# Vision-tower kernel: second-layer products with high and low weights of the last four units issued as one of 512 columns

### Which function is being tuned?

```python
h = _L0_tok_ref(x, ...)                       # patch embedding, 64 x 16 tokens x 256
h = h + _L0_attn_ref(_layernorm(h), ...)      # 16 heads of 16, rms norm, causal softmax
h = h + _L0_ffn_ref(_layernorm(h), ...)

def _L0_ffn_ref(x, W1, b1, W2, b2, Wu, bu):   # 4 experts, 256 -> 1024 -> 256
    u = jax.nn.sigmoid(jnp.einsum('bsd,do->bso', x, Wu) + bu)[..., 0]
    k = jnp.clip(jnp.ceil(u * n_exp), 1, n_exp).astype(jnp.int32)
    h = jax.nn.relu(jnp.einsum('bsd,edf->bsef', x, W1) + b1)
    y = jnp.einsum('bsef,efd->bsed', h, W2) + b2
    for i in range(1, n_exp + 1):
        e_idx = (s_idx + i - 1) % n_exp
        y_i = jnp.take_along_axis(y, e_idx[None, :, None, None], axis=2)[:, :, 0, :]
        out = out + jnp.where(k >= i, u / i, 0.0)[..., None] * y_i
    return out
```

### What does the change do?

In the last four units (6 to 9) the high-by-high and high-by-low products of the second layer become one product of 512 columns: the two halves of W2 now lie side by side in memory. Each group's sums take a whole PSUM bank, high half and low half, and `mix` adds the two halves in two VectorE operations, the second behind a semaphore of the first (`link`). The last group of the last unit stays as it was. The hidden blocks keep two banks to the end, where they had four from unit 6 on. The orders of the engines are unchanged. The diff, cut to its core:

```diff
-L2_BANKS = [(1,), (3,), (1,), (3,), (1, 3), (4, 5), (1, 3), (4, 5), (1, 3), (4, 5, 6, 7)]
-FREE_FROM = 6
+PAIRED_FROM = 6
+L2_BANKS = [(1,), (3,), (1,), (3,), (1, 3), (4, 5), (1, 3, 6, 7), (4, 5, 1, 3), (6, 7, 4, 5), (1, 3, 6, 7)]
...
-        w2h = [sb(f"w2h{i}", [P, FC, D], F32R) for i in range(2)]
-        w2l = [sb(f"w2l{i}", [P, FC, D], F32R) for i in range(2)]
+        w2b = [sb(f"w2b{i}", [P, FC, 2, D], F32R) for i in range(2)]
...
         def hidden_bank(k):
-            return bank[2 * (k % 2)] if k < FREE_FROM * FC else bank[(0, 2, 6, 7)[k % 4]]
+            return bank[2 * (k % 2)]
...
+        def l2_pair(n, j):
+            return bank[L2_BANKS[n][j]]
+
+        def paired(n, j):
+            return n >= PAIRED_FROM and not (n == LAST and j == len(UNITS[n][1]) - 1)
...
-                if 2 <= k < FREE_FROM * FC + 2:
+                if k >= 2:
                     pe.wait_ge(hid_ready, k - 1)
-                elif k >= FREE_FROM * FC + 4:
-                    pe.wait_ge(hid_ready, k - 3)
...
-                    first = f == 0 and (j % 2 == 0 or n == LAST)
+                    first = f == 0 and (j % 2 == 0 or n >= PAIRED_FROM)
                     if first and sums_taken(n, i):
                         pe.wait_ge(acc_ready, sums_taken(n, i))
...
-                    mm(o, hid_h[:, f, t], w2h[load % 2][:, f, :], first, False, False)
-                    mm(o, hid_h[:, f, t], w2l[load % 2][:, f, :], False, False, False)
-                    r = mm(o, hid_l[:, f, t], w2h[load % 2][:, f, :], False, f == FC - 1, False)
+                    w = w2b[load % 2][:, f, :, :]
+                    if paired(n, j):
+                        mm(l2_pair(n, j), hid_h[:, f, t], w.rearrange("p a d -> p (a d)"), first, False, False)
+                    else:
+                        mm(o, hid_h[:, f, t], w[:, 0, :], first, False, False)
+                        mm(o, hid_h[:, f, t], w[:, 1, :], False, False, False)
+                    r = mm(o, hid_l[:, f, t], w[:, 0, :], False, f == FC - 1, False)
...
             def mix(n, half=None):
...
-                    if j % 2 == 0 or n == LAST:
+                    if j % 2 == 0 or n >= PAIRED_FROM:
                         dve.wait_ge(l2_done, banks_before(n) + l2_bank(n, j) + 1)
+                    if paired(n, j):
+                        link(dve.scalar_tensor_tensor(acc[:, g, :], l2_pair(n, j)[:, D:2 * D], wmix[:, g, e:e + 1],
+                                                      acc[:, g, :], ALU.mult, ALU.add))
                     r = dve.scalar_tensor_tensor(acc[:, g, :], l2_sums(n, j), wmix[:, g, e:e + 1], acc[:, g, :],
                                                  ALU.mult, ALU.add)
```

More of the change, by code:

```diff
@@ L275, in wait_values, with halves, raw_quarter, wslots @@
                 eng.wait_ge(v_spread[g % 2], 64 * ((g - SPREAD_FROM) // 2 + 1))
-        def wslots(m):
+        def halves(t):
+            return t.rearrange("p (a b) -> p a b", a=2)
+        def raw_quarter(i):
+            return halves(raw[:, i % RAW, :])
+        def wslots(m, q):
             s = (m // 2) % 2
-            hi, lo = ((w2h, w2l) if m % 2 else (w1h, w1l))
-            return (hi[s][:, :, :].rearrange("p a b -> p (a b)"), lo[s][:, :, :].rearrange("p a b -> p (a b)"))
+            if m % 2:
+                return w2b[s][:, 2 * q:2 * q + 2, 0, :], w2b[s][:, 2 * q:2 * q + 2, 1, :]
+            c, f = q // 2, slice((q % 2) * 512, (q % 2 + 1) * 512)
+            return halves(w1h[s][:, c, f]), halves(w1l[s][:, c, f])
         def wait_slot_free(eng, m):
@@ L298, in l2_bank @@
         def l2_bank(n, j):
-            return j if n == LAST else j // 2
+            return j if n >= PAIRED_FROM else j // 2
         def l2_sums(n, j):
             b = bank[L2_BANKS[n][l2_bank(n, j)]]
-            return b[:, 0:D] if n == LAST else b[:, (j % 2) * D:(j % 2 + 1) * D]
+            return b[:, 0:D] if n >= PAIRED_FROM else b[:, (j % 2) * D:(j % 2 + 1) * D]
+        def l2_pair(n, j):
+            return bank[L2_BANKS[n][j]]
+        def paired(n, j):
+            return n >= PAIRED_FROM and not (n == LAST and j == len(UNITS[n][1]) - 1)
         def sums_taken(n, i):
@@ L542, in layer2 @@
                     o = l2_sums(n, j)
-                    mm(o, hid_h[:, f, t], w2h[load % 2][:, f, :], first, False, False)
-                    mm(o, hid_h[:, f, t], w2l[load % 2][:, f, :], False, False, False)
-                    r = mm(o, hid_l[:, f, t], w2h[load % 2][:, f, :], False, f == FC - 1, False)
-                    if f == FC - 1 and (j % 2 or n == LAST):
+                    w = w2b[load % 2][:, f, :, :]
[5 more added lines that the diff above has]
+                    r = mm(o, hid_l[:, f, t], w[:, 0, :], False, f == FC - 1, False)
+                    if f == FC - 1 and (j % 2 or n >= PAIRED_FROM):
                         r.then_inc(l2_done, 1)
@@ L657, in split_hi @@
                     act.wait_ge(wh_ready, i)
-                act.activation(wslots(m)[0][:, q * 512:(q + 1) * 512], raw[:, i % RAW, :], ACT.Copy).then_inc(wh_ready, 1)
+                act.activation(wslots(m, q)[0], raw_quarter(i), ACT.Copy).then_inc(wh_ready, 1)
             def hidden(n, fc):
@@ L742, in split_hi @@
                     pool.wait_ge(wh_ready, i)
-                pool.tensor_copy(wslots(m)[0][:, q * 512:(q + 1) * 512], raw[:, i % RAW, :]).then_inc(wh_ready, 1)
+                pool.tensor_copy(wslots(m, q)[0], raw_quarter(i)).then_inc(wh_ready, 1)
             def split_lo(m, q):
                 i = 4 * m + q
-                hi, lo = wslots(m)
-                f = slice(q * 512, (q + 1) * 512)
+                hi, lo = wslots(m, q)
                 pool.wait_ge(wh_ready, i + 1)
@@ L751, in split_lo @@
                     pool.wait_ge(wl_ready, i)
-                pool.tensor_tensor(lo[:, f], raw[:, i % RAW, :], hi[:, f].bitcast(F32), ALU.subtract).then_inc(wl_ready, 1)
+                pool.tensor_tensor(lo, raw_quarter(i), hi.bitcast(F32), ALU.subtract).then_inc(wl_ready, 1)
             pool.memset(vs[:, :, :, :, :, :, :].rearrange("p g c j i h d -> p (g c j i h d)"), 0.0).then_inc(pool_chain, 1)
@@ L930, in split_lo @@
                     dve.wait_ge(wl_ready, i)
-                dve.tensor_tensor(lo[:, f], raw[:, i % RAW, :], hi[:, f].bitcast(F32), ALU.subtract).then_inc(wl_ready, 1)
+                dve.tensor_tensor(lo, raw_quarter(i), hi.bitcast(F32), ALU.subtract).then_inc(wl_ready, 1)
             def hidden_lo(n, fc):
@@ L950, in bias, with mix @@
                 taken[1] += 1
-            def mix(n):
+            def mix(n, half=None):
                 e, groups, _ = UNITS[n]
@@ L958, in mix @@
                 for j, g in enumerate(groups):
-                    if j % 2 == 0 or n == LAST:
+                    if half is not None and j // 2 != half:
+                        continue
+                    if j % 2 == 0 or n >= PAIRED_FROM:
                         dve.wait_ge(l2_done, banks_before(n) + l2_bank(n, j) + 1)
+                    if paired(n, j):
+                        link(dve.scalar_tensor_tensor(acc[:, g, :], l2_pair(n, j)[:, D:2 * D], wmix[:, g, e:e + 1],
+                                                      acc[:, g, :], ALU.mult, ALU.add))
                     r = dve.scalar_tensor_tensor(acc[:, g, :], l2_sums(n, j), wmix[:, g, e:e + 1], acc[:, g, :],
                                                  ALU.mult, ALU.add)
-                    if j % 2 or n == LAST:
+                    if j % 2 or n >= PAIRED_FROM:
                         r.then_inc(acc_ready, 1)
-                taken[0] = banks_before(n + 1)
+                taken[0] = banks_before(n) + (2 if half == 0 else len(L2_BANKS[n]))
             dve.memset(vt[:, 0, :, :], 0.0).then_inc(scratch_ready, 1)
```

### What did one profiled run look like?

One profiled execution on the slowest core, in us unless ns is written; L12 is line 12 of the kernel. 1 busy time (PEld: TensorE's weight loads), 2 busy tenths in 40 slices (PEclk: granted clock), 3 DMA queues, 4 the chain that ended last, 5 costly groups with the idle time before them and its releaser, 6 DMA issues.

```text
span 249.9 us, 5265 instructions
## 1 busy us (share of the span) xinstructions
PE 244.0 (98%) x2050; PEld 221.1 (88%) x2050; DVE 170.2 (68%) x381; ACT 141.3 (57%) x277; POOL 79.2 (32%) x88
## 2 busy tenths in 40 slices
PE   8999998999999999999999999999999999999995
PEld 7878886999999999788898998999989998899995
DVE  0499989997898769999836899955326533522521
ACT  2449535996689765667964544458445544645400
POOL 3279888031000656771201100002006850800000
PEclk9999999999999999999999999999999999999999
DMA  7996754311021051345610000003100550000011
GB/s 237 367 299 223 249 153 105 70 48 41 0 31 15 3 167 27 104 130 81 174 41 0 4 0 0 3 0 120 52 0 4 166 168 0 3 0 0 0 45 42
DMA packets 26136, 19.81 MB, mean 79 GB/s; under 512 B 13808, under 2 KB 21632, under 8 KB 26112
## 3 DMA queue, kind: packets, MB, share of 16 engines
q1 hardware_dynamic: 26112, 19.48, 26.7%
HBM read 17.64 MB, written 1.05 MB: 75 GB/s over the span
## 4 chain that ended last, share of the span: by engine, by line
PE 88%; DVE 10%; issue 1%; POOL 0%; ACT 0%
PE psum L389 84%; DVE hid_l L936 2%; DVE nk L820 2%; DVE acc L880 1%; DVE nk L886 1%; PE psum L480 1%; DVE bnst L808 1%; PE psum L455 1%; PE psum L451 1%; PE psum L429 1%; DVE acc L961 1%; PE psum L498 1%; DVE nk L878 1%; POOL rstd L723 0%; DVE mv L809 0%
## 5 line engine op out<-in xcount | busy, mean ns | idle before, releaser
L936 DVE TENSOR_TENSOR hid_l<-hid,hid_h 128x512 fp32r<-128x512 f32 (+1 forms) x80 | 53.5, 680 | 46.6 <-ACT hid L671 46.3
L670 ACT ACTIVATE hid_h<-psum,keep_sb 128x512 fp32r<-128x512 f32 (+1 forms) x80 | 48.1, 601 | 64.9 <-PE psum L389 62.7
L389 PE MATMUL psum<-w2h,hid_h 128*128 128x256 f32 x256 | 72.9, 285 | 0.0
L389 PE MATMUL psum<-w2h,hid_l 128*128 128x256 f32 x256 | 72.4, 283 | 0.0
L389 PE MATMUL psum<-w2l,hid_h 128*128 128x256 f32 x256 | 72.4, 283 | 0.0
L389 PE MATMUL psum<-x2t_h,w1h 128*128 128x512 f32 (+1 forms) x160 | 58.0, 362 | 0.2 <-ACT hid L671 0.2
L389 PE MATMUL psum<-x2t_l,w1h 128*128 128x512 f32 (+1 forms) x160 | 56.0, 350 | 0.0
L389 PE MATMUL psum<-x2t_h,w1l 128*128 128x512 f32 (+1 forms) x160 | 55.5, 347 | 0.0
L389 PEld LDWEIGHTS psum<-w2h,hid_h 128*128 128x128 f32 x256 | 48.9, 191 | 2.1
L389 PEld LDWEIGHTS psum<-w2l,hid_h 128*128 128x128 f32 x256 | 48.9, 191 | 1.8
L389 PEld LDWEIGHTS psum<-w2h,hid_l 128*128 128x128 f32 x256 | 48.9, 191 | 0.0
(11 more groups left out here) (95 smaller groups left out, 287.6 us busy)
## 6 DMA issues: line engine op xcount, KB each, us to landing
raw<-w SPq DMA_DIRECT2D x48, 256.0 KB, 2.9
xt<-x_t SPq DMA_DIRECT2D x6, 384.0 KB, 5.1
head_sb<-head_t SPq DMA_DIRECT2D x3, 384.0 KB, 3.6
out<-acc SPq DMA_DIRECT2D x8, 128.0 KB, 2.1
vs<-vt SPq DMA_DIRECT2D x24, 32.0 KB, 2.1
b_sb<-b_rows SPq DMA_DIRECT2D x1, 512.0 KB, 5.9
head_sb<-x_t SPq DMA_DIRECT2D x1, 384.0 KB, 7.4
hid<-first SPq DMA_DIRECT2D x1, 256.0 KB, 4.4
```

The lines of the kernel that those rows point to most:

```text
L389: return pe.matmul(o, a, b, start=first, stop=last, skip_group_check=not group)
L670: act.activation(hid_h[:, fc, 0:width], ps, ACT.Relu, bias=b1)
L936: dve.tensor_tensor(hid_l[:, fc, 0:width], hid[:, k % HR, 0:width], hid_h[:, fc, 0:width].bitcast(F32), ALU.subtract).then_inc(hidl_ready, 1)
```

### How long did it take before?

| | |
|---|---|
| median of three runs | 252.26 us |
| profiled execution, its own time | 251.75 us |
| its span in the profile | 249.9 us |
| granted TensorE clock, mean | 1.00 of full speed (2.4 GHz) |
| TensorE matmul busy | 244.0 us (98%), 2050 instructions |
| VectorE busy | 170.2 us (68%) |
| ScalarE busy | 141.3 us (57%) |
| GpSimd busy | 79.2 us (32%) |
| chain that ended last | PE 88%, DVE 10% |
| its last pieces | 47.35 us of PE matmuls from 199.88 us on, then one `mix` operation of 0.48 us |

### What happened to the run time?

Run time stayed within half a per cent, up by 0.29%.

The changed kernel takes 252.55 us, the median of 22 runs (251.79 to 253.64), against 252.01 us in 22 runs of the kernel before (251.29 to 252.42). The ratio is 1.0029, with a 95% interval of 1.0019 to 1.0039: slower by about 0.7 us (the two medians differ by 0.54 us). The profiled execution took 253.5 us, with a span of 251.7 us at full granted clock.

The account below looks back on a forecast made before the run. The prediction took TensorE's issue time and its new waits alone to bound the changed stretch: 252.26 - 1.2 (joining) + 1.2 (last low part) + 0.3 (banks) = 252.5 us, no change, range 251.5 to 253.4 us.

Parts of the forecast that it names:

- a change within 0.3%: Whole kernel: time stays within 0.3% of before, chance 0.56; faster was given 0.14 and slower 0.30.
- That TensorE alone bounds the stretch, and that loads are hidden: From 199.88 us on: the chain is 47.35 us of TensorE matmuls without a gap, weight loads hidden, so joining saves little.
- The gain of joining: Units 6 to 9: a group's three products take 0.342 to 0.352 us instead of 0.36; 0.8 to 1.8 us saved, likeliest 1.2.
- The wait for the last low part: Last unit's first group, eighth block: TensorE wants the low part at 238.0 us, it ends at 239.2; new wait 1.2 us.
- The two waits for banks: Group 3 of units 7 and 8: the banks taken over come free 0.15 us late each, 0.3 us together.
- The strongest way to slower: Narrow products keep 0.120 us everywhere: only 0.8 us back against 1.5 us of waits, 253.0 us or a little over.
- The two hidden banks to the end, and the layout: Hidden blocks: their two banks have over 2 us to spare; the sum had no term for banks or layout.

### Why was the prediction nearly right, and where its sum was short?

Main cause of the outcome: joining the products gave back 0.97 us of TensorE's issue, and the doubled `mix` work on VectorE, at its old places in the order, made TensorE wait three times for 1.96 us together: 1.32 us for the low part of the last hidden block and 0.64 us for two PSUM banks, each taken away by a change of VectorE's order alone. The net of 1.0 us in the trace of the stretch is 0.7 us, 0.5 to 1.0, in the ratio of the runs, which is slower by 0.29%. With all three waits removed and the products joined, the kernel took 250.74 us against 251.84 us before, ratio 0.9964.

- **The forecast** was 252.5 us (its terms add up to 252.56), +0.3 us on the median known then, and a change within 0.3% as the likeliest case. The median came to 252.55 us. That the time was hit so closely is luck: before's median over more runs is 252.01 us, 0.25 us under the one the sum started from, and the change was about that much larger than forecast, 0.54 us by the medians and 0.7 us by the ratio. It is clear of the noise; whether it is under 0.3% the interval, 0.19% to 0.39%, doesn't settle.
- **That TensorE alone bounds the stretch, and that loads are hidden:** held. With all three waits gone its chain was one unbroken piece to the last `mix`. Joining took away 120 products and with them 120 weight loads of 0.19 us, 23 us of loads, and only 0.97 us came back: the loads had been covered.
- **The gain of joining:** forecast 1.2 us within 0.8 to 1.8 us (from its own steps the upper end would be 1.9 us), measured 0.97 us. A group's joined and narrow product together were forecast at 0.342 to 0.352 us and came to 1.40 / 4 = 0.35 us, at the slow end.
- **The wait for the last low part:** forecast 1.2 us, since the low part of the last hidden block stands behind `mix` in VectorE's order and four pairs of 0.91 us would end near 238.5 us after a start at 234.84 us. The mechanism held: after the change they took 235.51 to 239.24 us, 3.73 us, and the low part behind them was ready at 239.84 us. Moving only this low part ahead of half of `mix` took 1.32 us off the stretch.
- **The two waits for banks:** forecast 0.3 us together, 0.15 us each for a bank that `mix` empties late; mixing the first two groups earlier took 0.64 us away. This is the step that failed most. TensorE went on 0.24 us late each time instead of 0.15 us: the second pair of `mix` ended 1.23 us after the start of the unit's first second-layer block, where 0.15 us late would be 1.20 us, and TensorE resumed 0.06 us behind that end. On top of it every wait, the one for the low part too, cost a restart of about 0.1 us: the first product after it took 0.33 to 0.35 us to the next start instead of 0.23. The first weight load after a wait starts together with its product and is not covered, which fits this but wasn't tested by itself. The sum had no term for the restart; it is 0.3 us over the three waits.
- **The strongest way to slower** was that narrow products keep 0.120 us everywhere, for 253.0 us. The loss was of that size and this was part of it, with a gain 0.23 us less than forecast; the larger part came from the waits, 1.96 us where 1.5 us was forecast.
- **The two hidden banks to the end, and the layout:** forecast free, with over 2 us to spare for the banks. With these alone, and nothing joined, the stretch took 79.39 us, the same as before, and the time's ratio was 1.0013 (0.9998 to 1.0029).

What stays open: the trace's 1.02 us against the runs' 0.7 us, whose interval ends at 0.98 us. For the four other kernels the change of the stretch in one trace lies inside the interval of the runs. Profiled executions differ by up to 1.0 us at 9 us already, where the first loads have landed, and in one of the six a VectorE addition at 36 us took 0.42 us instead of about 1.45, which moved everything behind 38 us by 0.76 us. Both lie ahead of the change and can be in any run's time; what sets them wasn't tested.

### What carries over to other kernels?

Here, where TensorE streamed without a gap, joining two products that share the stationary operand gained only in the step between starts: 0.35 instead of 0.36 us for a group. The accumulation that it moves to another engine has to be placed anew: look for what stands behind the lengthened work in that engine's fixed order, and which banks it empties late. Here the same joined products were 0.29% slower in the old order and 0.36% faster with two moves in VectorE's order.

### What did the hardware show that was not expected?

- A wait of TensorE costs more than its length: the first product after it took 0.33 to 0.35 us to the next start instead of 0.23 us, three times out of three; with some of the waits removed, the three that were left in two other traces cost the same (0.33 to 0.34 us).
- Narrow products of 256 columns start 0.12 us apart, and one that stands behind a wide product takes 0.11 to 0.12 us to the next start. A wide product of 512 columns takes 0.23 to 0.24 us. So the cost goes nearly with the columns: two narrow ones 0.24 us, one wide 0.23 us, although the two need two weight loads.
- Two VectorE operations of 0.48 us start 0.40 us apart when free and 0.51 us apart when the second waits for a semaphore of the first.
- The same VectorE addition of 128x256 took 1.45 to 1.49 us in five profiled executions and 0.42 us in a sixth; no run shows why.
